# Four edits to the order of a fused attention and feed-forward kernel: a held low half, a moved low half, swapped banks, a last tile in one piece

## The edit

- GpSimd, in `first_body` and `body`: before the third low half of layer 2, it waits until VectorE has written the fourth low half of the gated layer of the tile ahead.
- VectorE, in `body` and `without_attention`: the fourth low half of layer 2 of the tile behind goes between the per-chunk statistics of x1 and their aggregation.
- The pairs of PSUM banks of the gated layer swap: even m now write `ps_z[0]`, odd m `ps_z[1]`. The waits of TensorE that guard the banks move accordingly, and two more products of 128 columns keep TensorE busy at the start.
- The last tile takes statistics, variance and inverse root for all four chunks at once, and adds x1 itself instead of the copy of it that a DMA made.

```diff
--- before.py
+++ after.py
@@ -199,7 +199,7 @@
 
         def z_bank(tile, m, i):
 
-            return ps_h[i] if m == 2 and is_number(tile, 0) else ps_z[(m + 1) % 2][i]
+            return ps_h[i] if m == 2 and is_number(tile, 0) else ps_z[m % 2][i]
 
         def low_done(layer, tile, m):
             by_pool, by_dve = (hb_lo_done, hb_lo_last) if layer == 1 else (hc_lo_done, hc_lo_last)
@@ -279,7 +279,6 @@
             store((q, 0))
             keep_x1((q + 1, 0))
             store((q, 1))
-            keep_x1(LAST)
             store((q + 1, 0))
             for h in range(2):
                 part = slice(2 * h, 2 * h + 2)
@@ -327,6 +326,7 @@
                 gelu_low(tile, 0, 2)
                 gelu_low(tile, 1, 2)
                 inverse_root(ahead2, 1)
+                wait(pool, ha_lo_done, count(ahead1, K))
                 gelu_low(tile, 2, 2)
 
             def body(tile):
@@ -380,10 +382,8 @@
                 pool.wait_ge(ha_hi_done, m + 1)
                 nc.gpsimd.tensor_tensor(ha_lo[:, m, :], h_a[m % 2][:], ha_hi[:, m, :].bitcast(F32), ALU.subtract).then_inc(ha_lo_done, 1)
             steps(first_body, body, without_attention, last_body, pool.Fori)
-            for h in range(2):
-                part = slice(2 * h, 2 * h + 2)
-                pool.wait_ge(last_stats, 4 * h + 3)
-                nc.gpsimd.tensor_tensor(rstd[:, 3, part], var_eps[:, 3, part], neg_half[:, part], ALU.pow).then_inc(last_rstd, 1)
+            pool.wait_ge(last_stats, 4)
+            nc.gpsimd.tensor_tensor(rstd[:, 3, :], var_eps[:, 3, :], neg_half[:], ALU.pow).then_inc(last_rstd, 1)
 
         @block.scalar
         def _(act):
@@ -655,9 +655,12 @@
                                                           x_in[b][:, c, :], mult, add)
                 last.then_inc(x1_done, 1)
 
-            def x1_stats(tile):
+            def x1_token_stats(tile):
                 wait(dve, x1_done, count(tile))
                 token_stats(tile, 2, lambda c: x1[tile[1]][:, c, :])
+
+            def x1_stats(tile):
+                x1_token_stats(tile)
                 variances(tile, 2)
 
             def x2_normed(tile):
@@ -736,8 +739,9 @@
             def body(tile):
                 ahead2, ahead1, behind = after(after(tile)), after(tile), before(tile)
                 ahead3 = None if is_number(tile, TILES - 3) else after(ahead2)
-                x1_stats(ahead1)
+                x1_token_stats(ahead1)
                 gelu_low(behind, K - 1, 2)
+                variances(ahead1, 2)
                 if ahead3 is not None:
                     x_stats(ahead3)
                 x2_normed(ahead1)
@@ -857,33 +862,30 @@
             steps(first_body, body, without_attention, last_body, dve.Fori)
 
             for h in range(2):
-                chunks = (2 * h, 2 * h + 1)
-                part = slice(2 * h, 2 * h + 2)
                 dve.wait_ge(ffn_ps, TILES + h)
-                for c in chunks:
+                for c in (2 * h, 2 * h + 1):
                     last = nc.vector.bn_stats(stats[:, 3, c, :], LAST_T[h][:, chunk(c)])
                 last.then_inc(last_stats, 1)
-                dve.wait_ge(last_stats, 4 * h + 1)
-                by_itself(dve, dve_turns)
-                for c in chunks:
-                    last = nc.vector.bn_aggr(mean_var[:, 3, c, :], stats[:, 3, c, :])
-                last.then_inc(last_stats, 1)
-                dve.wait_ge(last_stats, 4 * h + 2)
-                nc.vector.tensor_scalar(var_eps[:, 3, part], mean_var[:, 3, part, 1], eps_col[:], ones[:], add, mult).then_inc(last_stats, 1)
-
-                dve.wait_ge(result_done, TILES - 1)
-                for c in chunks:
-                    last = nc.vector.tensor_scalar(ffn_n[:, c, :], LAST_T[h][:, chunk(c)], mean_var[:, 3, c, 0:1], None, sub)
-                last.then_inc(last_stats, 1)
-            dve.wait_ge(x1_late_done, TILES * 16)
+            dve.wait_ge(last_stats, 2)
+            by_itself(dve, dve_turns)
+            for c in range(CHUNKS):
+                last = nc.vector.bn_aggr(mean_var[:, 3, c, :], stats[:, 3, c, :])
+            last.then_inc(last_stats, 1)
+            dve.wait_ge(last_stats, 3)
+            nc.vector.tensor_scalar(var_eps[:, 3, :], mean_var[:, 3, :, 1], eps_col[:], ones[:], add, mult).then_inc(last_stats, 1)
+
+            dve.wait_ge(result_done, TILES - 1)
+            for c in range(CHUNKS):
+                last = nc.vector.tensor_scalar(ffn_n[:, c, :], LAST_T[c // 2][:, chunk(c)], mean_var[:, 3, c, 0:1], None, sub)
+            last.then_inc(last_stats, 1)
             dve.wait_ge(stored[1], (TILES // 2 - 1) * 16)
-            for h in range(2):
-                dve.wait_ge(last_stats, 4 * (h + 1))
-                dve.wait_ge(last_rstd, h + 1)
-                for c in (2 * h, 2 * h + 1):
-                    last = nc.vector.scalar_tensor_tensor(result[1][:, c, :], ffn_n[:, c, :], rstd[:, 3, c:c + 1],
-                                                          x1_late[:, c, :], mult, add)
-                last.then_inc(last_result_done, 1)
+            dve.wait_ge(last_stats, 5)
+            dve.wait_ge(last_rstd, 1)
+            for c in range(CHUNKS):
+                last = nc.vector.scalar_tensor_tensor(result[1][:, c, :], ffn_n[:, c, :], rstd[:, 3, c:c + 1],
+                                                      x1[1][:, c, :], mult, add)
+                if c % 2 == 1:
+                    last.then_inc(last_result_done, 1)
 
         @block.tensor
         def _(pe):
@@ -941,7 +943,7 @@
 
             def x2_transposed(tile):
                 wait(pe, x2_done, count(tile))
-                wait(pe, silu_done, count(before(tile), K, K - 1))
+                wait(pe, silu_done, count(before(tile), K))
                 transpose4(ps_z[1][0], lambda c: x2[:, c, :]).then_inc(x2T_ps, 1)
 
             def keep_warm(bank, products):
@@ -967,7 +969,7 @@
                     if m != 2 or not is_number(tile, 0):
                         wait(pe, silu_done, count(tile, K, m - 1))
                     for i, column in enumerate((W_1, W_2)):
-                        if m == 0 and i == 1 and queries_in_bank:
+                        if m == 1 and i == 1 and queries_in_bank:
                             wait(pe, y_done, count(after(tile)))
                         part(z_bank(tile, m, i)[:], column + m * P, x2T_hi[:], True, False)
                         last = part(z_bank(tile, m, i)[:], column + m * P, x2T_lo[:], False, True)
@@ -997,7 +999,7 @@
 
                 def last_layer(tile):
                     weights_rounded(tile, 3, parts_of(3))
-                    wait(pe, silu_done, TILES * K if is_number(tile, TILES - 1) else count(after(tile), K))
+                    wait(pe, silu_done, count(after(tile), K, K - 1))
                     for k in range(K):
                         wait(pe, hc_hi_done, count(tile, K, k + 1))
                         part(ps_z[0][1][:], W_3 + k * P, hc_hi[:, k, :], k == 0, False)
@@ -1065,8 +1067,8 @@
                     ffn_transposed(behind)
                     x2_transposed(ahead1)
                     hidden_layer(tile, 3, 1)
-                    gated_layer(ahead1, 0, queries_in_bank=False)
-                    gated_layer(ahead1, 1)
+                    gated_layer(ahead1, 0)
+                    gated_layer(ahead1, 1, queries_in_bank=False)
                     hidden_layer(tile, 0, 2)
                     gated_layer(ahead1, 2)
                     hidden_layer(tile, 1, 2)
@@ -1111,11 +1113,11 @@
                         last.then_inc(ffn_ps, 1)
 
                 t0, t1 = (0, 0), (0, 1)
-                keep_warm(ps_z[0][0], 4)
+                keep_warm(ps_z[0][0], 6)
                 x2_transposed(t0)
                 keep_warm(ps_z[0][0], 4)
-                gated_layer(t0, 0, queries_in_bank=False)
-                gated_layer(t0, 1)
+                gated_layer(t0, 0)
+                gated_layer(t0, 1, queries_in_bank=False)
                 gated_layer(t0, 2)
                 retained(t1)
                 gated_layer(t0, 3)
```

## The program it belongs to

```python
x = x + _layernorm(attn(_layernorm(x)))     # q, k, v products; scores * decay mask; no softmax
x = x + _layernorm(ffn(_layernorm(x)))
...
def ffn(x):
    h = silu(_tlin(x, w1_w, w1_s)) * _tlin(x, w2_w, w2_s)     # 128 -> 512
    h = gelu(_tlin(h, h1_w, h1_s))                            # 512 -> 512
    h = gelu(_tlin(h, h2_w, h2_s))                            # 512 -> 512
    return _tlin(h, w3_w, w3_s)                               # 512 -> 128
```

## Baseline

| | before |
|---|---|
| time, median of 3 (lowest to highest) | 472.88 us (472.83 to 473.31) |
| profiled execution, its own time | 473.64 us |
| its span | 471.8 us |
| granted TensorE clock, mean | 0.99 |
| TensorE matmul (PE) busy | 448.1 us, 95% |
| TensorE weight load (PEld) busy | 365.9 us, 78% |
| VectorE (DVE) busy | 359.9 us, 76% |
| ScalarE (ACT) busy | 330.2 us, 70% |
| GpSimd (POOL) busy | 220.9 us, 47% |
| chain that ended last | PE 46%, DVE 30%, issue 13%, ACT 6%, POOL 2% |

### Profiler output for the unedited kernel

How to read it: one execution, slowest core, us unless ns; L and a number is a source line. 1 busy time by engine, 2 the same in 40 slices (tenths; PEclk the granted TensorE clock), 3 DMA queues, 4 the chain that set the end, 5 groups by cost and what they waited for, 6 DMA issues and landing times.

```text
span 471.8 us, 7937 instructions
## 1 busy us (share of the span) xinstructions
PE 448.1 (95%) x2306; PEld 365.9 (78%) x2306; DVE 359.9 (76%) x1085; ACT 330.2 (70%) x591; POOL 220.9 (47%) x191
## 2 busy tenths in 40 slices
PE   6789899999999999999999999999999999999893
PEld 5576768878787887878788787878788787877683
DVE  5766887868888786888868688797868777787625
ACT  3546577777777777786776777777777777867753
POOL 1526244562635446363544646264454625444343
PEclk9979999999999999999999999999999999999998
DMA  8010000101010010101002010100201010000102
GB/s 291 36 45 24 1 24 0 46 24 47 22 47 22 0 49 18 44 22 44 22 0 66 0 44 22 44 22 0 67 0 44 24 45 1 15 31 1 45 1 67
DMA packets 20247, 16.16 MB, mean 34 GB/s; under 512 B 1024, under 2 KB 17664, under 8 KB 19968
## 3 DMA queue, kind: packets, MB, share of 16 engines
q1 hardware_dynamic: 19936, 15.67, 10.1%
q10 hardware_dynamic: 288, 0.21, 0.3%
HBM read 7.48 MB, written 4.19 MB: 25 GB/s over the span
## 4 chain that ended last, share of the span: by engine, by line
PE 46%; DVE 30%; issue 13%; ACT 6%; POOL 2%; DMA 1%; DVEq 1%; ACTq 0%; POOLq 0%; SPq 0%
PE ps_h L961 24%; PE ps_z L961 9%; DVE stats L595 6%; DVE gate L678 5%; DVE h_a L684 4%; ACT ha_hi L441 4%; DVE ha_lo L610 4%; DVE x L654 3%; DVE mean_var L602 3%; PE ps_att L918 3%; PE ps_z L892 3%; PE ps_z L903 2%; PE ps_att L910 2%; DVE hc_lo L610 2%; PE ps_att L892 2%
## 5 line engine op out<-in xcount | busy, mean ns | idle before, releaser
L453 ACT ACTIVATE h_g<-ps_h,scales 128x512 f32<-128x512 f32 x127 | 87.2, 687 | 64.0 <-PE ps_h L961 63.6
L961 PE MATMUL ps_h<-hb_hi,w_hi 128*128 128x512 f32 (+1 forms) x256 | 101.9, 398 | 1.7 <-ACT hc_hi L455 1.7
L961 PE MATMUL ps_h<-ha_lo,w_hi 128*128 128x512 f32 x256 | 102.1, 399 | 1.2 <-DVE ha_lo L610 0.8
L961 PE MATMUL ps_h<-ha_hi,w_hi 128*128 128x512 f32 x256 | 101.8, 398 | 0.0
L961 PE MATMUL ps_h<-hb_lo,w_hi 128*128 128x512 f32 (+1 forms) x256 | 99.4, 389 | 0.0
L297 POOL TENSOR_TENSOR rstd<-var_eps,neg_half 128x4 f32<-128x4 f32 x63 | 69.0, 1094 | 63.7 <-DVE var_eps L607 60.6
L303 POOL TENSOR_TENSOR hc_lo<-h_g,hc_hi 128x512 fp32r<-128x512 f32 x47 | 60.7, 1291 | 78.2 <-ACT hc_hi L455 78.2
L610 DVE TENSOR_TENSOR ha_lo<-h_a,ha_hi 128x512 fp32r<-128x512 f32 x61 | 60.6, 993 | 18.3 <-ACT ha_hi L441 18.3
L303 POOL TENSOR_TENSOR hb_lo<-h_g,hb_hi 128x512 fp32r<-128x512 f32 x48 | 61.8, 1288 | 20.4 <-ACT hb_hi L455 20.4
L961 PEld LDWEIGHTS ps_h<-ha_lo,w_hi 128*128 128x128 f32 x256 | 48.1, 188 | 16.4 <-DVE ha_lo L610 6.3
L441 ACT ACTIVATE ha_hi<-h_a 128x512 fp32r<-128x512 f32 x64 | 40.7, 636 | 27.9 <-DVE h_a L684 27.9
(11 more groups left out here) (124 smaller groups left out, 766.9 us busy)
## 6 DMA issues: line engine op xcount, KB each, us to landing
x_in<-in_x SPq DMA_DIRECT2D x16, 256.0 KB, 2.8
x_late<-x SPq DMA_DIRECT2D x16, 256.0 KB, 2.4
out<-result SPq DMA_DIRECT2D x15, 256.0 KB, 2.6
w_raw<-in_ffn_w SPq DMA_DIRECT2D x2, 1024.0 KB, 9.4
w_raw<-in_ffn_w SPq DMA_DIRECT2D x1, 512.0 KB, 6.4
w_raw<-in_ffn_w SPq DMA_DIRECT2D x1, 256.0 KB, 10.5
out<-result SPq DMA_DIRECT2D x2, 128.0 KB, 1.8
table<-in_table ACTq DMA_DIRECT2D x1, 193.5 KB, 3.3
```

Of the source, the lines that this page charges most:

```text
L453: nc.scalar.activation(h_g[m][:], ps_h[m % 2][:], ACT.Gelu, scale=s_m).then_inc(done, 1)
L961: return nc.tensor.matmul(out, w, half if exact else half.bitcast(F32), start=start, stop=stop)
```

## Expected

The prediction took TensorE to bound the kernel in the steady tiles, with two waits for VectorE a tile. It summed 472.9 - 5.3 (those waits) - 0.5 (last tile) = 467.1 us, range 465.2 to 470.2.

## Measured

Faster: a run takes 2.2% less time than it did.

| | before | after |
|---|---|---|
| time, median (lowest to highest) | 473.10 us (472.83 to 473.50) | 462.52 us (462.26 to 462.71) |
| ratio, 95% interval | | 0.9775 [0.9758, 0.9792] |
| span of the profiled execution | 471.8 us | 460.5 us |
| granted TensorE clock, mean from 100 to 400 us | 1.00 | 1.00 |
| TensorE matmul busy | 448.1 us, 95% | 439.2 us, 95% |

A forecast was written before the change was run, and what follows sets the result against it.

The forecast's parts named there:

- What bounds the kernel: In the steady tiles: TensorE, 95% busy, so only its two waits a tile for VectorE's low halves are worth time.
- How much of the idle time is TensorE's: At both waits of the weight loads: 0.27 us a wait taken off, leaving 4.2 and 2.0 us, 6.2 in all.
- The cut from 6.2 to 5.3 us: In the steady tiles: 5.3 of the 6.2 us counted, as VectorE's hc_lo would end near 232.4, not 232.2.
- the collision of the two engines' low halves: In layer 2: GpSimd's low half runs from about 230.5 to 231.8, where VectorE's hc_lo wants to start, 231.5.
- The contention that the hold takes away: At ha_lo: 1.04 us beside GpSimd's low half, 0.69 for hc_lo with none beside it; held back, ends 0.35 earlier.
- Bank swap and last tile: Swap: moves a wait for y that costs almost nothing. Last tile: no wait for x1's copy, about 0.5 us won.
- The way to slower: Low halves collide, TensorE waits for GpSimd's third or VectorE's fourth: 0.3 us longer in 14 tiles, 477 us; slower 0.05.
- The root of the residual: In the steady tiles: comes some 0.5 us later, but x2's transposes have over 1 us to spare.

## Looking back

### Why the prediction was wrong in size, though its mechanism held

The main cause of the 10.6 us: in each tile TensorE waited twice for a low half made by VectorE, and it lost 0.63 us by that in a steady tile, 8.7 us over the 14 bodies. With the two low half edits alone (GpSimd's third low half of layer 2 held back until VectorE has written `ha_lo`, the fourth low half of the gated layer; VectorE's `hc_lo`, the fourth low half of layer 2, put ahead of an aggregation) the kernel took 464.6 us beside 473.2, 8.6 us less.

- **What bounds the kernel.** The prediction said that TensorE does, and that its waits for VectorE's two low halves are what can be won. It held. The weight loads' idle time for `hc_lo` fell from 8.0 to 0.2 us, for `ha_lo` from 6.3 (in 16 waits) to 1.8 (in 3), where the prediction had counted all 16 as gone.
- **How much of the idle time is TensorE's: the step that failed.** The prediction took 0.27 us off each wait, for it compared the step into the waiting matmul (0.53 us) with a usual step (0.23) and counted 0.30 lost. But the step behind that matmul is long too: 0.34 instead of 0.23. Counted from the first product of a layer to the first of the next, `last_layer` lost 2.24 - 1.81 = 0.43 us and the hidden layer ahead of it 2.04 - 1.84 = 0.20, where the prediction had 0.30 and 6.3 / 16 - 0.27 = 0.12. What is free of the idle time of a weight load is thus 0.57 - 0.43 or 0.36 - 0.20, some 0.15 us, and not 0.27. Two more waits bear this out, both with GpSimd's hold alone: idle 0.40 and 0.20 us, `last_layer` 0.25 and 0.05 us too long. With it 8.0 - 14 x 0.15 = 5.9 us, and for the 13 waits on `ha_lo` that went away 4.5 - 13 x 0.15 = 2.6, together 8.5 where the prediction had 6.2. With `hc_lo` moved alone, the time fell to 467.0 us from 473.2; 14 x 0.43 = 6.0 us forecasts that, 14 x 0.30 = 4.2 doesn't.
- **Why the step behind is long.** The program waits for the low half ahead of both the weight load and the matmul, though the weights don't depend on it. In the steady stream a weight load (0.19 us) starts together with the matmul before it. Behind the wait it starts at 233.03, together with its own matmul, and the next weight load, which would start with that matmul, comes 0.11 us later, at 233.14. So the rows fit a load that is no longer hidden; no kernel was run that waits between the load and the matmul. The Trainium skill, "TensorE: Matmul & The Clock Gate", section "Step-by-step: what each phase is for", says that in a stream the drain of one matmul overlaps the fill of the next, and that an isolated one can't hide its drain. No run here shows whether that has a part in the 0.11 us.
- **The cut from 6.2 to 5.3 us.** The prediction held some of the gain back for the collision of the two engines' low halves. The collision came as forecast: `hc_lo` took 1.22 us instead of 0.69. It ended at 227.79, its weight load started at 227.85, 0.05 us later than it would have, and the matmul came on time. A wait starts to cost when the load is idle for more than 0.15 us, of which 0.04 is usual, so some 0.07 us were still free (an estimate from these rows). Only the first body shows a cost of the collision worth naming, 0.1 us. So next to nothing had to be held back.
- **The contention that the hold takes away.** The prediction read `ha_lo` at 1.04 us in one tile and gave the hold 0.35 us. In every second tile it took 1.27 and the hold brings 0.59. This didn't enter the sum, as either is enough for that wait, but it is part of why the hold alone brought 6.1 us, to 467.1. The Trainium skill, "SBUF — State Buffer", section "Who interferes with whom", says that a VectorE instruction with two SBUF inputs contends with a GpSimd instruction that reads SBUF, for ports that are locked to one of them, and that the order of issue decides which one blocks. The trace agrees: GpSimd's low half ended at 230.19 before and at 227.25 after, and VectorE's, begun before that, ended 0.55 and 0.54 us later in both cases, while alone it takes 0.68.
- **Bank swap and last tile.** The prediction gave them nothing and 0.5 us. The swap takes off a wait of 0.12 us in every second tile, for ScalarE's copy of y, the queries: 0.8 us in the trace. Alone it measured 472.6 beside 473.2, a ratio whose interval, 0.9981 to 1.0002, takes in 1. The last tile's edit alone measured 472.8 beside 473.5, 0.7 us less.
- **The way to slower**, TensorE waiting for GpSimd's third low half or VectorE's fourth, 0.3 us in each tile, didn't come: no wait for GpSimd's low half of layer 2 stands among TensorE's waits, and only one of 0.2 us for VectorE's. It was closer than the matmuls' starts tell, by the 0.07 us above. The root of the residual came some 0.5 us later, as forecast, and no transpose of x2 waited for it in a steady tile.

So 8.7 us where 5.3 were counted are 3.4 of the 4.8 us by which the gain was underrated, the bank swap some 0.6 and the last tile 0.2; the rest is within the interval. The same sum with 8.7 gives 463.7 us, below the range, which ended at 465.2.

### What to carry to other kernels

Measure what a wait costs a pipelined engine over a whole group of products, from its first to the first of the next group, before the wait and in a group without one; the single step into the wait leaves out a part. Look at what the wait holds up: here it was the weight load, so that the slack counts to its start and not to that of the matmul. Look at more than one tile where the order of the work alternates, as a contention can be 0.36 us in one and 0.59 in the next. And when two engines' instructions exclude each other, let the one that nobody waits for go second: its delay, and even the collision that it makes later, cost next to nothing as long as some slack is left.

### What the runs showed of the hardware that was not expected

A weight load that stood idle for 0.20, 0.36, 0.40 and 0.57 us cost TensorE 0.05, 0.20, 0.25 and 0.43 us: all but some 0.15. Behind the matmul of 128x512 that had waited, the next one came 0.34 us later instead of 0.23. Two edits that both shortened one wait, worth 6.2 and 6.1 us alone, were worth 8.6 together.
